# Four graph layers on eight cores: the order of layer 0's bias sum, weight splits and turned transitions

### What is the reference?

```python
def _L0_gnn_ref(X, A, Wv, bv, aw, ab, Wk, bk):        # X: 128 graphs x 64 nodes x 512
    Xw = X @ Wv + bv
    sj = Xw @ aw[:d, 0]
    si = Xw @ aw[d:, 0]
    e = jax.nn.leaky_relu(sj[:, None, :] + si[:, :, None] + ab[0], negative_slope=0.2)
    alpha_matrix = A * jnp.exp(e)
    transition = alpha_matrix / (jnp.sum(alpha_matrix, axis=-1, keepdims=True) + 1e-12)
    H = jnp.zeros(X.shape[:-1] + (d,), dtype=X.dtype)
    Xk = X
    for k in range(3):
        H = H + Xk @ Wk[k] + bk[k]
        Xk = jnp.einsum('bij,bjd->bid', transition, Xk)
    return jax.nn.relu(H)

x = _layernorm(x + _L0_gnn_ref(x, adj, ...))   # layer 0
# layers 1 to 3 (a three-step graph convolution, two attention layers) follow in the same form
```

### What was edited?

Four reorderings, with no operation added or removed. The product that sums the hop biases is issued behind the two that broadcast the edge vectors, and its copy on ScalarE goes behind chunk 2 of hop 1's weight. ScalarE splits each chunk of hop 2's weight one place further ahead of the edge weights. In the loop, `turn_trans(p + 1)` moves from behind hop 2's product to behind hop 1's, with its high half on ScalarE and its low half on VectorE moved behind the work in between. The second pair's exponential and transition move into the loop's first turn, behind hop 1's halves.

```diff
@@ tensor engine
                 def arrived(c, p):
                     if p == 0:
                         if c == C - 1:
-                            sum_hop_biases()
                             broadcast_edge_const()
                         wait_split(pe, HOP1, c)
                     elif c == 0:
                         broadcast_edge_vectors()
+                        sum_hop_biases()
...
                 hop2(p + 2)
-                turn_trans(p + 1)
                 if p + 3 == PAIRS:
                     turn1(0)
                 mix_hop0(p)
                 hop1(p + 2)
+                turn_trans(p + 1)
                 edge_broadcast(p + 2)
@@ scalar engine
             for c in range(1, C):
                 high_chunk(HOP1, c)
+                if c == HALF:
+                    high(bias_hop[:], bias_hop_ps, s["rows_mm"], 3, s["rows_out"])
             high_chunk(HOP2, 0)
-            high(bias_hop[:], bias_hop_ps, s["rows_mm"], 3, s["rows_out"])
+            high_chunk(HOP2, 1)
             act.wait_ge(s["rows_mm"], 4)
             nc.scalar.activation(half_edge_const, edge_const_ps, ACT.Copy, scale=0.5).then_inc(s["rows_out"], 1)
             edge_split(0)
-            for c in range(1, C):
-                high_chunk(HOP2, c)
-                edge_split(c)
+            high_chunk(HOP2, 2)
+            edge_split(1)
+            high_chunk(HOP2, 3)
+            edge_split(2)
+            edge_split(3)
...
             trans_high(0)
-            edge_exp(1)
             for p in range(PAIRS - 2):
                 y1_high(p)
-                trans_high(p + 1)
+                if p == 0:
+                    edge_exp(1)
                 edge_columns(p + 2)
                 y2_high(p + 2)
+                trans_high(p + 1)
                 if p + 3 < PAIRS:
                     x0T_high(p + 3)
@@ vector engine
             x0T_low(2)
-            transition(1)
             for p in range(PAIRS - 2):
                 y1_low(p)
-                trans_low(p + 1)
+                if p == 0:
+                    transition(1)
                 if p == 3:
                     bias_product()
                 y2_low(p + 2)
                 hop_bias(p)
                 hop_sum(p)
+                trans_low(p + 1)
                 if p + 3 < PAIRS:
                     x0T_low(p + 3)
```

### Where does the old version spend its time?

One profiled execution on the slowest core, in us unless ns is written; L12 is line 12 of the kernel. 1 busy time (PEld: TensorE's weight loads), 2 busy tenths in 40 slices (PEclk: granted clock), 3 DMA queues, 4 the chain that ended last, 5 costly groups with the idle time before them and its releaser, 6 DMA issues.

```text
span 309.0 us, 4776 instructions; the slowest of 8 cores (306.6 to 309.0 us)
## 1 busy us (share of the span) xinstructions
PE 297.9 (96%) x1658; PEld 255.5 (83%) x1658; DVE 217.8 (70%) x616; ACT 131.5 (43%) x295; POOL 87.8 (28%) x94
## 2 busy tenths in 40 slices
PE   8999999999999999999999999999999999999990
PEld 5587788888888888888878888898989898999990
DVE  2755667767776775778795334588787878699885
ACT  3375316432534545446432245445324444346543
POOL 3244021122213009915650006524013131311111
PEclk9599999999999999999999999999999999999997
DMA  7998593032203100404404000000000000000113
GB/s 179 317 322 238 106 259 115 0 104 75 62 0 85 53 2 1 136 0 138 137 1 138 0 1 2 0 0 2 0 2 1 0 2 0 2 1 36 68 55 117
DMA packets 13140, 21.30 MB, mean 69 GB/s; under 512 B 2359, under 2 KB 3127, under 8 KB 13116
## 3 DMA queue, kind: packets, MB, share of 16 engines
q1 hardware_dynamic: 13104, 20.98, 23.3%
q10 hardware_dynamic: 12, 0.01, 0.0%
HBM read 18.89 MB, written 2.10 MB: 68 GB/s over the span
## 4 chain that ended last, share of the span: by engine, by line
PE 87%; DVE 6%; DMA 2%; issue 2%; ACT 2%; SPq 0%; DVEq 0%; ACTq 0%
PE bank L434 50%; PE bank L453 10%; PE bank L671 7%; PE bank L424 6%; PE bank L445 5%; PE bank L646 4%; DMA raw<-in_L_gnn_Wk_dram 2%; PE bank L694 2%; DVE blocks L1125 1%; ACT xs L850 1%; PE bank L695 1%; DVE xs L1416 0%; PE bank L536 0%; DVE nodes L1117 0%; DVE bank L1185 0%
## 5 line engine op out<-in xcount | busy, mean ns | idle before, releaser
L836 ACT ACTIVATE nodes<-bank 128x512 fp32r<-128x512 f32 (+1 forms) x49 | 28.6, 586 | 73.4 <-PE bank L434 61.7
L1117 DVE TENSOR_TENSOR nodes<-bank,nodes 128x512 fp32r<-128x512 f32 x40 | 27.6, 691 | 32.0 <-ACT nodes L836 31.6
L434 PE MATMUL bank<-w_hop_q_v_qk,featT 128*128 128x320 f32 (+1 forms) x264 | 49.8, 338 | 0.0
L376 POOL TENSOR_TENSOR cols<-cols 128x1 f32<-128x1 f32 x32 | 18.4, 575 | 110.2 <-DVE cols L1137 110.2
L434 PE MATMUL bank<-w_gcn_v,featT 128*128 128x512 f32 x192 | 47.7, 397 | 0.0
L434 PEld LDWEIGHTS bank<-w_hop_q_v_qk,featT 128*128 128x128 f32 x264 | 41.9, 188 | 3.3
L434 PEld LDWEIGHTS bank<-w_gcn_v,featT 128*128 128x128 f32 x192 | 35.6, 188 | 8.1
L434 PE MATMUL bank<-w_hop_edge_gcn,featT 128*128 128x512 f32 (+2 forms) x240 | 42.1, 328 | 0.0
L434 PEld LDWEIGHTS bank<-w_hop_edge_gcn,featT 128*128 128x128 f32 x240 | 36.0, 189 | 4.7
L850 ACT ACTIVATE xs<-xs,cols 128x512 f32<-128x512 f32 (+1 forms) x32 | 25.3, 804 | 18.2 <-DVE cols L1142 18.2
L434 PE MATMUL bank<-w_gcn_m,featT 128*128 128x512 f32 x96 | 24.2, 401 | 0.0
(11 more groups left out here) (148 smaller groups left out, 507.4 us busy)
## 6 DMA issues: line engine op xcount, KB each, us to landing
raw<-in_L_gnn_Wk_dram SPq DMA_DIRECT2D x12, 256.0 KB, 7.9
raw<-in_L_gnn_W_dram SPq DMA_DIRECT2D x12, 256.0 KB, 8.4
xT_raw<-in_xT_dram SPq DMA_DIRECT2D x8, 256.0 KB, 4.1
xs<-in_x_dram SPq DMA_DIRECT2D x8, 256.0 KB, 6.9
out_dram<-xs SPq DMA_DIRECT2D x7, 256.0 KB, 2.0
raw<-in_L_gnn_Wv_dram SPq DMA_DIRECT2D x4, 256.0 KB, 7.8
raw<-in_L_gnn_Wq_w_dram SPq DMA_DIRECT2D x4, 256.0 KB, 3.8
raw<-in_L_gnn_Wk_w_dram SPq DMA_DIRECT2D x4, 256.0 KB, 3.4
```

The costliest lines, as they stand in the source:

```text
L376: nc.gpsimd.tensor_tensor(rstd[layer][p], var_eps[layer][p], minus_half, ALU.pow) \
L434: last = mm(dst, featT[:, p % IN_FLIGHT, a, c, :], w[:, b, c, cols], start=c == 0 and i == 0, stop=stop and c == C - 1 and i == 2)
L836: return nc.scalar.activation(dst, src, ACT.Copy)
L1117: ve.tensor_tensor(dst, src, high.bitcast(F32), ALU.subtract).then_inc(done, 1)
```

### How long did it take before?

| | |
|---|---|
| three runs | 311.06, 326.17, 326.44 us (median 326.17) |
| profiled execution: its own time | 311.03 us |
| its span on the slowest core, of 306.6 to 309.0 | 309.0 us |
| TensorE (PE) busy | 297.9 us, 96% |
| weight loads (PEld) busy | 255.5 us, 83% |
| VectorE (DVE) busy | 217.8 us, 70% |
| ScalarE (ACT) busy | 131.5 us, 43% |
| GpSimd (POOL) busy | 87.8 us, 28% |
| chain that ended last | PE 87%, DVE 6%, DMA 2%, issue 2%, ACT 2% |

### What was expected?

TensorE was taken to bound layer 0, busy 46.4 of 47 us, so only waits could change. The sum was 311.0 - 0.85 + 3.6 = 313.8 us, likeliest 313.3 as losses partly overlap with the gain; range 310.2 to 328.5 us.

### What happened to the run time?

The edit cost 1.4% of the run time.

The changed kernel took 315.45 us (median of 4 runs, 315.03 to 317.22). Against the kernel before, the ratio is 1.0145, with a 95% interval of 1.0118 to 1.0172: slower by 1.2 to 1.7%, about 4.5 us on 311.1.

A forecast was written before the change was run, and what follows sets the result against it.

The forecast's parts named there:

- a start that gains 0.5 us: Start: the bias product (1.12 us) moves ahead of the second pair's first chunk and swallows a 0.48 us wait; 0.5 us gained.
- a first turn of the loop that gains 0.35: Loop's first turn: the transition goes behind hop 1's low half, and the 0.35 us wait at 35.82 goes.
- a loop that loses 3.6: Loop: VectorE takes the next input and next transition only after the turned transition, which waits for hop 1's product; losses 3.6 us.
- an overlap of losses and gains: Whole sum: part of the losses overlaps with the gain, so 313.3 us is likeliest instead of 313.8.
- The transition begins near 41.1 us and ends hop 1's low half just in time: Loop, VectorE: transition at 41.1 instead of 39.73, hop 1's low half ending near 46.0, hop 0's mix at 45.97; slack used up.
- The third pair's wait grows by 1.2 us: Next turn: VectorE also has the adjacency's low half (1.38 us), and a 0.36 us wait exists at 56.77; 1.2 us added.
- The next three turns lose 0.9 us: Three turns after that: they carry the normalisation ahead of the exponential, 0.3 us each, 0.9 us lost.
- The last edge broadcast loses 1.5 us: Last turn: the broadcast (91.74) waits for layer 1's first input, now behind the turned transition on both engines; 1.5 us lost.
- The upper end of the range, 328.5 us: Whole kernel: range kept open to 328.5 us because earlier runs of the same kernel reach 326.44 us.

### Why was the prediction wrong in size: the loop's loss was found but too small, the start's gain was not there?

The forecast was 313.3 us against 311.0, slower by 2.3 us and within 2%, by a start that gains 0.5 us, a first turn of the loop that gains 0.35, and a loop that loses 3.6. Measured were 315.45 us and a ratio of 1.0145, about 4.5 us. The direction and the mechanism of the loop held; the size was half of what came. Three steps of the sum failed: the gain of 0.5 us at the start, which was not there (by the mean of all cores the start cost about 0.5 us instead); the loop with its first turn, put at a loss of 3.25 us net, which was 4.0; and 0.5 us taken off for an overlap of losses and gains, of which the runs show nothing.

The main cause: each operand of a product is split into a high half on ScalarE and a low half on VectorE. In the loop, the next input's halves and the next transition were queued on ScalarE and VectorE behind the halves of a turned transition that TensorE now turned about 4 us later (at 39.10 us instead of 35.19), behind hop 1's product. Those engines work in order, VectorE finished hop 1's low half too late, and TensorE waited 1.89, 0.67 and 1.67 us where it had waited 0.36, none and 0.21. From hop 2's first product to layer 1's first product TensorE took 81.1 us instead of 77.1. With the turn alone put back it took 77.6 us; with the turn left late and the next input put ahead of it on the two engines, 77.5 us; with the adjacency's low half also moved behind hop 1's, 76.0 us, at a ratio to the kernel before of 0.9987 (0.9956 to 1.0019).

Point by point:

- **The wait in the loop's first turn (0.35 us) goes.** Right: at 35.60 us TensorE mixes without a wait. TensorE, 0.41 us behind the kernel before at the turn's start, was 0.15 us ahead of it at the turn's end, 0.56 us gained, as the turn of the block left that place too.
- **The transition begins near 41.1 us and ends hop 1's low half just in time.** Right: it began at 40.84 us, and the second pair's mix did not wait.
- **The third pair's wait grows by 1.2 us.** Mis-sized: by 1.53, from 0.36 to 1.89. VectorE's adjacency work (1.37 us) was counted, ScalarE's high half of the same adjacency (1.26 us), which now stood behind the late turn and kept the exponential back, was not; VectorE idled 1.03 us for that exponential instead of 0.68. With VectorE's part of it moved behind hop 1's low half, the wait was 0.49 us.
- **The next three turns lose 0.9 us.** Mis-sized: they lost 1.6 us. Two turns lost 0.29 and 0.38 us, about the 0.3 forecast for each, and the third, ahead of the last broadcast, 0.9 (0.67 us of it one wait). In that turn GpSimd subtracts two weight chunks instead of one, and the last step of VectorE's transition takes 2.39 us instead of 1.41 (the last section); in the kernel before it took as long there, but TensorE did not wait for it. That this 1.0 us is what made the third turn dearer fits the trace and was not tested.
- **The last edge broadcast loses 1.5 us, as layer 1's first input stands behind the turned transition.** Right: 1.67 us of wait instead of 0.21, 1.46 more. With that input put ahead it was gone.
- **The bias product fills a wait of 0.48 us at the start.** This is the step that failed outright. The wait stood on one core of eight, the slowest, whose trace was read; on the other seven TensorE had no gap over 0.15 us there. With the start's moves alone the kernel's ratio was 1.0028 (0.9997 to 1.0058), which rules out a gain of 0.5 us. On the slowest core of the changed kernel the product took 1.91 us in its new place, at a granted clock of 0.50, where it had taken 1.12. With the bias product alone put back in the changed kernel the ratio was 1.0137 (1.0076 to 1.0198), too wide an interval to tell its own share.

Together: the loop and its first turn came to +4.0 us, where the sum had +3.25. The rest, about 0.5 us of the 4.5, lies outside that stretch. The record points to the start: on the slowest cores of the two profiled executions hop 2's first product came at 19.30 us instead of 18.88, and with the start's moves alone the mean span of all cores was 308.7 us (96 cores) against 308.1 (240 cores), with a mean granted clock of 0.985 or less on 40 of the 96 and on 43 of the 240. So the start stood at about +0.5 where the sum had -0.5; which of the start's three moves does it (the bias product, its copy on ScalarE, the order of hop 2's splits) is open. The upper end of the range, 328.5 us, was far wider than the measured spread of 315.03 to 317.22 us asked for.

### What carries over to other kernels?

When an operation is moved later on one engine, follow its consumers' queues and not only its own result: list what is written behind them on each in-order engine, this turn and the next, and put ahead what does not need the moved result. Here the result itself was in time, and 3.6 of 4.0 us came back when one input was put ahead of its halves. Before a wait is booked as room to fill, look for it on the other cores too: the slowest core's trace shows also what made it the slowest.

### What did the runs show of the hardware?

**One wait of 1.9 us can cost 1.6 us more.** On one core of the changed kernel, and on four of eight of the same kernel with the bias product put back to its old place, the granted clock fell to 0.50 (1.2 GHz) soon after the wait of 1.9 us, and twelve products that take 2.96 us took 4.50. From hop 2's first product to layer 1's first these cores, and only they, took 82.7 us instead of 81.1. TensorE and the granted clock on such a core of the changed kernel (start and duration; then stretch, length, busy PE, PEld, DVE, ACT and POOL, clock, DMA share, GB/s):

```profile
56.22 0.94 PE L453 MATMUL bank<-nodes,blocksT 128*128 128x512 f32 x3 [1.91 <-DVE nodes L1122]
56.99 4.50 PE L434 MATMUL bank<-w_hop_q_v_qk,featT 128*128 128x512 f32 x12
```

```profile
56.00:57.00 1.00, 0.78 (x4) 0.68 (x5) 0.67 (x2) 0.00 (x0) 0.00 (x0) 1.00 0.00 0
57.00:58.00 1.00, 1.00 (x5) 0.81 (x4) 0.77 (x2) 0.00 (x0) 0.00 (x0) 0.80 0.00 0
58.00:59.00 1.00, 1.00 (x3) 0.74 (x3) 0.62 (x1) 0.00 (x0) 0.00 (x0) 0.50 0.00 0
```

No core of the kernels whose longest wait there was 1.4 us or less showed it, and of the 16 cores with the wait of 1.9 us eleven did not either. The Trainium skill, "TensorE: Matmul & The Clock Gate", section "What's actually happening", describes two clock levels, 1.2 and 2.4 GHz, the lower one after idleness; the rows agree on the levels (0.50 and 1.00), and show that the fall came on some cores and not on others with the same wait.

**VectorE's last step of a transition takes 1.4 us instead of 0.52 beside one large subtraction of GpSimd, and 2.4 us beside two.** In the loop of the kernel before, its two small operations took 1.42 us on a core where GpSimd's 128x512 subtraction of 1.30 us had begun 0.20 us earlier (first fence); ahead of the loop, in the changed kernel and with GpSimd idle, they took 0.52 (second); and in the last turn of the changed kernel's loop, beside two such subtractions of 2.54 us together, 2.39 (third).

```profile
39.79 1.30 POOL L371 TENSOR_TENSOR w_gcn_m<-raw,w_gcn_m 128x512 fp32r<-128x512 f32 x1 [12.80 <-ACT w_gcn_m L836]
...
39.99 1.42 DVE L1125 TENSOR_SCALAR blocks<-work,cols 64x64 f32<-64x64 f32 x2
```

```profile
29.95 0.52 DVE L1130 TENSOR_SCALAR blocks<-work,cols 64x64 f32<-64x64 f32 x2
```

```profile
86.24 2.54 POOL L371 TENSOR_TENSOR w_gcn_v<-raw,w_gcn_v 128x512 fp32r<-128x512 f32 x2 [7.19 <-ACT w_gcn_v L836]
...
86.44 2.39 DVE L1130 TENSOR_SCALAR blocks<-work,cols 64x64 f32<-64x64 f32 x2
```

In the first of the three they ended 0.32 us after GpSimd did, as if the second had waited for it. The Trainium skill, "SBUF — State Buffer", section "SBUF: two separate sides", says that some VectorE operations and those of GpSimd take a shared pair of ports in turn, each for its whole instruction; the trace agrees. This 0.9 us lies on the chain that TensorE waited for; no run here took the subtraction away, so its share of the loss is not shown.
